# Expert rounds scaled by their gates: two of four in one DVE instruction each, ACT the others, with new order tables

## The chip, the cores and the metric

One Trainium2 chip, all 8 cores, one launch. Each core runs the same program on 4 of the 32 sequences and no core waits for another. The metric is the device time of the slowest core in microseconds (us), the median of the runs. The profile shows the slowest core of one execution. The engines are PE (TensorE; PEld is its weight load), DVE (VectorE), ACT (ScalarE), POOL (GpSimd) and SP, which issues the DMAs.

## The reference

A network of two layers on `x` of 32 sequences x 256 tokens x 128 channels, everything in float32. Eight blocks are added to `x` in turn: grouped attention with a tanh cap (a), a low-rank mixture (f1), full attention (b), the low-rank mixture again (f2), a delta-rule recurrence (d, s, r), a mixing block (g1), a gated recurrence with a short convolution (h) and the mixing block again (g2). The change is in the mixing block, which runs twice:

```python
h = _rmsnorm(x, gamma1)
q = (h @ Wq + bq).reshape(b, t, H, HD)                       # 16 heads of 8
kv = ((h @ Wdown + bdown) @ Wup + bup).reshape(b, t, H, 2 * HD)
k, v = jnp.split(kv, 2, axis=-1)
att = jax.nn.softmax(jnp.einsum('bthd,btgd->bthg', q, k) / np.sqrt(HD), axis=-1)   # heads against heads, per token
out = jnp.einsum('bthg,btgd->bthd', att, v).reshape(b, t, D)
x = x + (out @ Wo + bo)
h2 = _rmsnorm(x, gamma2)
gate = jax.nn.softmax(h2 @ Wg + bg, axis=-1)                 # 8 experts
combined = jnp.einsum('btd,edf,bte->btf', h2, We, gate)
return x + combined
```

## The kernel before

A core treats its 4 sequences as 4 lanes, 0 to 3. Each lane has its own SBUF buffers (`bands`, `arena`, `x`, `x1`, `VX`, `small`, `stat`, all numbered by lane) and two of the eight PSUM banks. Every block is written once per engine as a generator of steps, and a step ends at a `yield`. The order of the four lanes' steps on an engine is a string of digits in the table `ORDER`: the digit is the lane whose next step the engine issues. So the order within a lane is fixed by the code, and the tables set only how the lanes are interleaved on each of the five engines. Engines work strictly in this order and wait on semaphores; a step whose input is late holds all that stands behind it on its engine.

The mixing block (`g_layer`), per lane, in order: a norm (PE L337, L340, ACT and DVE), the small projections (PE L1119, L1123, L1132), the scores of heads against heads on DVE (L1104 twice, then the reductions L1231, L1233, L1235 and L1236), an exponential on ACT (L1188), normalisation on DVE (L1239 to L1241), the weighted values on DVE (L1110, then L1249 which adds two halves, once for each of the two token tiles), a transposing sum on PE with the identity (L1141), the copy of it (ACT L1191), the output projection (PE L1146), the residual (DVE L1253), a second norm (ACT L349, PE L340, ACT L353 and L354, DVE L377), the gate logits (PE L1151) and their softmax (DVE L1262 to L1265, ACT L1196, DVE L1268 to L1270).

Then come the experts, in 4 rounds. A round r is one token tile of 128 tokens (r // 2) and four of the eight experts (r % 2). PE computes 128 tokens x 4 experts x 128 channels into the lane's second bank (L1161, one bank of 512 floats). ACT reads the bank in four instructions of 128 x 128, each multiplied by one column of the gates, a number per token (L1204), and writes `bands`. PE then sums the four blocks into the lane's first bank by matmuls with the identity (L1177). There is only one bank for the rounds, so PE may issue round r only when round r - 1 has been scaled. In PE's code the experts of round r stand ahead of the sum of round r - 1. In g2, the last block, the sum is made the other way round (block as the weights, giving tokens on the partitions), with `x` itself added by a matmul at each token tile (L1172), and ACT copies the result out (L1372) for the store.

```python
for n in range(4):
    expert = 4 * r + n
    ins = e.activation(gated[:, r, n, :], ps[:, BANK + 1, n * P:(n + 1) * P], ACT.Identity, bias=ZERO,
                       scale=small[:, 3, expert:expert + 1])
ins.then_inc(sem(L + "gated"), 1)
```

With 4 lanes and two mixing blocks there are 32 rounds and 128 of these ACT instructions.

Of the kernel before, what the change touches and what calls it, by code (L numbers as in the profile page):

```python
# [46 lines left out]
RING = 8  # L47
HALVED = (0, 1)
# [35 lines left out]
def once(names):  # L84
# [6 lines left out]
    pe=("00013213102021312203012123013320000010101200000012003123000000210312101000010112112312210001011132122200"  # L91
        "12123011222132221311111332001333310210232022021100131033133233132221132123323300000300302300030000203111"
        "10231103110213012102113031001120000020310230003030101010001033101310011111221221022112112102202122120120"
        "21113230330312330123031332323323120302101322220031130002132323122232213231323331132132221333233223111132"
        "33000023320002030332300203000230200020132000223010101310302130231201212303113111311001011333131122121121"
        "11221220120123211313223200332332032202323322320232013203231212033032123331303232023030301033103103103111"
        "10010112012122212133330310210211322002022223222331133212333300331131222002330033303211021121002232133000"
        "013331111221102220123213233232223231323233233333"),
    act=("00011213210233102320011030212122330030003010100210012010210300120120120101231231221100312312012311223230"
        "10123003132001100112323331301012233312312223320030302302020330000002132301010310111130013111110010101022"  # L100
        "02102120220010203010120301103023232323231231123113113121111332231302022333221323322222332221002300322032"
        "00333330333323201111113113000100002222221022031333113330001213011100030100112000200212303210201332101211"
        "2111123133220131231313223222032012202220333333330333012220123310131231113021222223232332031333233"),
    dve=("01320102001302010021210001110010111313322222222333332333030001001000000011101011011101100000101012121111"
        "10000101020000000000202212012020221312311112111313332112233311311131232322223223333333330222222030222222"
        "02200220222000020330333033333333130313133003300111111111010100000000010100100001100220211110111111211110"
        "21011210121322222330021020000300203330320203323310330021132222122012332222213312212102022122101021331033"
        "11031303103333332300330330313122003211211321123232021122301123011232100002100223331332233333123232230312"
        "12131212013212122322030000333231333313023030101111302222222200330033312033311101002000002022312101213113"
        "1303133121110220201010210033331222322312112121311223223332323233332332222322233333333"),  # L110
    pool=("132000112233000011002201012121311232332233001313000020021001331111112223232233223333"),
    sp=("00010112212233330000111101222233332300000011111122222233333302101233"))
# [44 lines left out]
    act_gated=[("g1_gated", 2 * TT), ("g2_gated", 2 * TT)],  # L157
# [11 lines left out]
def build(nc, x_in, weights, columns, rows, consts, out):  # L169
# [11 lines left out]
    with ctx:  # L181
# [60 lines left out]
        def lane_of(lane):  # L242
# [852 lines left out]
            def g_layer(e, eng, L, ready):  # L1095
# [19 lines left out]
                if eng == "pe":  # L1115
# [36 lines left out]
                    ins.then_inc(sem(L + "logits"), 1)  # L1152
                    for r in range(2 * TT + 1):
                        yield 40 + 1.5 * r
                        if r < 2 * TT:
                            t, quad = divmod(r, 2)
                            if r == 0:
                                e.wait_ge(*after(L + "e0"))
                            else:
                                e.wait_ge(*after(L + "gated", r))  # L1160
                            e.matmul(ps[:, BANK + 1, :], xn[:, t * P:(t + 1) * P], W("g_e", quad * 4 * P, (quad + 1) * 4 * P), start=True, stop=True)\  # L1161
                                .then_inc(sem(L + "experts"), 1)
                        if r:
                            yield 40 + 1.5 * r
                            if r == 2 * TT:
                                e.wait_ge(*after(L + "gated"))
# [13 lines left out]
                if eng == "act":  # L1180
# [16 lines left out]
                    for r in range(2 * TT):  # L1197
                        yield 41 + 1.5 * r
                        if r == 0:
                            e.wait_ge(*after(L + "gate"))  # L1200
                        e.wait_ge(*after(L + "experts", r + 1))
                        for n in range(4):
# [4 lines that stand above are left out]
                if eng == "dve":  # L1207
# [62 lines left out]
                    e.tensor_tensor(tile(3), tile(2), by_token(stat[:, 2, :]), ALU.mult).then_inc(sem(L + "gate"), 1)  # L1270
                    if L == "g2_":
                        return
# [304 lines left out]
```

## Time and profile before

| | us |
|---|---|
| median of 3 runs | 615.2 (614.38 to 616.54) |
| the profiled execution | 612.62 |
| its span on the slowest core, core 0 | 610.8 |
| spans of the 8 cores | 601.6 to 610.8 |
| busy: PE, DVE, ACT, POOL on core 0 | 471.5, 401.0, 335.8, 120.3 |

Times in the rows are counted from the start of core 0's span. Up to about 120 us ACT and POOL are busiest (block a), up to 260 us PE and DVE (blocks f and b), from 220 to 412 us the recurrence makes PE and DVE wait for each other in small steps, and from 412 us to the end the mixing blocks and block h fill the time. "Idle before, releaser" tells how long the engine stood still before an instruction, and which instruction's end let it go on. The number after a row's x counts instructions as the chip ran them: a float32 matmul of the program runs as two, so L1161 has 64 of them for 32 rounds, and "x8" of L1177 is one round's sum.

### The profile page before, as it was taken

Reading aid. Unit: us, or ns where it says so; the run is one execution under the profiler, and the core shown is the slowest. Engines: PE = TensorE matmul, PEld = TensorE weight load, DVE = VectorE, ACT = ScalarE, POOL = GpSimd, SP = SyncE. Lnnn points to the kernel's source line nnn. Section 1 sums busy time; section 2 is a strip of 40 time slices with the busy share of each in tenths; the row PEclk is TensorE's granted clock in tenths of the full one; section 3 lists DMA queues with packets and bytes.
Section 4 is the critical chain, followed back from the end, with each engine's and each line's share of the span. In section 5 each row is a group of like instructions: output and inputs, shape, how many; then the busy total and the mean of one; then the engine's idle time right before and its main releaser. Section 6 shows DMA issues by size and latency. Waiting matters only on the chain.

```text
span 610.8 us, 15084 instructions; the slowest of 8 cores (601.6 to 610.8 us)
## 1 busy us (share of the span) xinstructions
PE 471.5 (77%) x6520; PEld 304.4 (50%) x6520; DVE 401.0 (66%) x861; ACT 335.8 (55%) x694; POOL 120.3 (20%) x96
## 2 busy tenths in 40 slices
PE   6825788777989888879756787797789786985887
PEld 3412444433634343555543576664466464663765
DVE  4790002758759977562358978639996899969940
ACT  3546999941666488412432120145687887861455
POOL 9923665420354235300000000000000000000000
PEclk9855889978989999975885677599899999696799
DMA  7357000053034110210011110000000000000001
GB/s 195 132 121 138 1 2 2 16 117 78 0 91 104 19 13 10 39 21 2 4 23 19 21 21 3 4 2 1 1 0 2 0 1 1 1 1 0 1 0 35
DMA packets 33870, 18.96 MB, mean 31 GB/s; under 512 B 19148, under 2 KB 32652, under 8 KB 32972
## 3 DMA queue, kind: packets, MB, share of 16 engines
q1 hardware_dynamic: 33804, 18.00, 13.5%
q8 instruction: 51, 0.84, 0.6%
q14 instruction: 15, 0.12, 0.1%
HBM read 11.18 MB, written 6.72 MB: 29 GB/s over the span
## 4 chain that ended last, share of the span: by engine, by line
PE 33%; DVE 33%; ACT 15%; DMA 10%; issue 6%; POOL 1%; SPq 1%; DVEq 0%; ACTq 0%; POOLq 0%
PE ps L897 5%; DVE bands L1104 4%; DVE bands L1110 4%; PE ps L476 4%; PE ps L1141 4%; DMA bands<-q_out 3%; PE ps L1161 3%; PE ps L337 2%; DVE VX L1233 2%; ACT arena L492 2%; PE ps L449 2%; DMA gram_out<-arena 2%; ACT bands L1204 2%; ACT L235 2%; DVE VX L1231 2%
## 5 line engine op out<-in xcount | busy, mean ns | idle before, releaser
L449 PE MATMUL ps<-bands 128*128 128x256 bf16 (+1 forms) x256 | 47.4, 282 | 24.6 <-ACT arena L492 10.6
L1204 ACT ACTIVATE bands<-ps,eps,small 128x128 f32<-128x128 f32 x128 | 48.0, 456 | 31.9 <-PE ps L1161 26.6
L501 ACT ACTIVATE arena<-ps,eps 128x512 f32<-128x512 f32 x64 | 42.7, 683 | 24.2 <-PE ps L449 23.7
L813 POOL TENSOR_TENSOR arena<-arena 128x512 f32<-128x512 f32 x32 | 40.7, 1286 | 75.9 <-ACT arena L501 39.6
L897 PE MATMUL ps<-arena,bands 32*32 32x16 f32 (+1 forms) x1984 | 34.3, 202 | 20.3 <-DVE arena L975 13.6
L1161 PE MATMUL ps<-w_sb,arena 128*128 128x512 f32 x64 | 41.3, 732 | 10.1 <-ACT bands L1204 10.0
L791 DVE TENSOR_REDUCE arena<-ps 128x2 f32<-128x512 f32 x64 | 41.7, 686 | 7.4 <-PE ps L744 7.0
L636 POOL TENSOR_TENSOR arena<-arena,const_sb 128x512 f32<-128x512 f32 x32 | 40.1, 1277 | 31.6 <-ACT arena L499 31.6
L897 PEld LDWEIGHTS ps<-arena,bands 32*32 32x32 f32 x1984 | 27.1, 122 | 37.6 <-issue 18.7
L449 PEld LDWEIGHTS ps<-bands 128*128 128x128 bf16 x256 | 18.0, 102 | 54.2 <-ACT arena L492 20.0
L340 PE MATMUL ps<-arena,const_sb 128*128 128x256 f32 x88 | 32.3, 452 | 13.0 <-ACT arena L349 7.0
L1141 PE MATMUL ps<-const_sb,bands 128*128 128x128 f32 x256 | 39.2, 313 | 3.6 <-DVE bands L1249 3.6
L1141 PEld LDWEIGHTS ps<-const_sb,bands 128*128 128x128 f32 x256 | 37.1, 223 | 8.5 <-DVE bands L1249 6.2
L1104 DVE TENSOR_TENSOR bands<-arena,ps 128x2048 f32<-128x2048 f32 x16 | 35.9, 2282 | 5.8 <-PE ps L1132 5.8
L476 PE MATMUL ps<-arena,VX 128*32 128x256 f32 (+1 forms) x512 | 38.4, 402 | 1.1 <-POOL arena L813 0.6
L1110 DVE TENSOR_TENSOR bands<-VX,ps 128x2048 f32<-128x2048 f32 x16 | 36.5, 2283 | 0.3
L492 ACT ACTIVATE arena<-ps 128x384 f32<-128x384 f32 x64 | 27.7, 513 | 11.4 <-PE ps L449 11.3
L744 PE MATMUL ps<-bands 128*128 128x256 bf16 x128 | 25.5, 299 | 8.6 <-DMA bands<-q_out 4.4
L514 DVE TENSOR_TENSOR arena<-ps,arena 128x256 f32<-128x256 f32 x8 | 3.4, 419 | 42.5 <-ACT arena L509 42.5
L897 PE MATMUL ps<-bands 32*32 32x32 f32 (+1 forms) x1504 | 25.4, 226 | 7.4 <-issue 3.9
L337 PE MATMUL ps<-x,const_sb 128*128 128x256 f32 x64 | 24.4, 469 | 7.1 <-DVE x L1275 3.1
L897 PEld LDWEIGHTS ps<-bands 32*32 32x32 f32 x1504 | 22.1, 129 | 12.5 <-issue 11.3
(268 smaller groups left out, 1033.3 us busy)
## 6 DMA issues: line engine op xcount, KB each, us to landing
bands<-q_out SPq DMA_DIRECT2D x8, 384.0 KB, 6.3
w_sb<-weights_dram SPq DMA_DIRECT2D x1, 2284.0 KB, 18.3
q_out<-arena SPq DMA_DIRECT2D x8, 192.0 KB, 2.7
bands<-k_out SPq DMA_DIRECT2D x4, 384.0 KB, 5.6
const_sb<-consts_dram SPq DMA_DIRECT2D x1, 1360.0 KB, 9.7
q_out<-arena SPq DMA_DIRECT2D x8, 128.0 KB, 2.3
k_out<-arena SPq DMA_DIRECT2D x4, 192.0 KB, 2.2
x<-x_dram_in SPq DMA_DIRECT2D x4, 128.0 KB, 3.5
```

The lines of the kernel that those rows point to most:

```text
L449: ins = pe.matmul(ps[:, BANK, t * SEQ:(t + 1) * SEQ - lo], KX[:, hk, t * P:(t + 1) * P], QX[:, h, lo:SEQ], start=True, stop=True)
L476: ins = pe.matmul(ps[STRIP * g:STRIP * (g + 1), BANK + 1, (where - 2) * SEQ + lo:(where - 1) * SEQ], lhs, rhs, start=(i == 0 and t == 0 an ...
L501: act.activation(PR[:, n % RING, 0:width], scores, ACT.Exp, scale=scale, bias=ZERO)\
L636: e.tensor_tensor(v, v, tri, ALU.mult).then_inc(sem("a_masked"), 1)
L791: e.tensor_reduce(neg_max[:, :, n], ps[:, BANK + n % 2, :].rearrange("p (t k) -> p t k", t=TT), AX_X, ALU.max, negate=True).then_inc(sem(" ...
L813: e.tensor_tensor(PS[:, s:s + 2, :], PR[:, n:n + 2, 0:SEQ], PR[:, n:n + 2, SEQ:2 * SEQ], ALU.add)\
L897: ins = pe.matmul(out[two], lhs[two], rhs[two], skip_group_check=True, **flags)
L1104: return eng_.tensor_tensor(products[t].rearrange("p (h g d) -> p h g d", h=HEADS, g=HEADS), q_tok[:, t].unsqueeze(2).broadcast_to([P, HEA ...
L1110: return eng_.tensor_tensor(products[t].rearrange("p (g h d) -> p g h d", g=HEADS, h=HEADS), scores[:, t].rearrange("p h g -> p g h").unsq ...
L1141: ins = e.matmul(half(1)[:, t * P:(t + 1) * P], products[t][:, n * P:(n + 1) * P], K("ident"), start=(t == 0 and n == 0), stop=(n == sums ...
L1161: e.matmul(ps[:, BANK + 1, :], xn[:, t * P:(t + 1) * P], W("g_e", quad * 4 * P, (quad + 1) * 4 * P), start=True, stop=True)\
L1204: ins = e.activation(gated[:, r, n, :], ps[:, BANK + 1, n * P:(n + 1) * P], ACT.Identity, bias=ZERO, scale=small[:, 3, expert:expert + 1])
```

## The change

In both mixing blocks, rounds 1 and 3 of each lane are scaled by DVE, in one instruction of 128 x 512 each: the bank is read as 4 experts x 128, the four gates are broadcast along the 128. ACT keeps rounds 0 and 2, still four instructions each. A new semaphore counts DVE's rounds, and PE waits for the engine that scaled the round before. DVE's two new steps stand behind its gate softmax, ahead of the final addition to `x`. All five order tables are new: they differ from the first block on, not only in the mixing blocks. Of the tables one line stands here for all.

```diff
+GATED_ON_DVE = (1, 3)
...
 ORDER = dict(
-    pe=("00013213102021312203012123013320000010101200000012003123000000210312101000010112112312210001011132122200"
+    pe=("01010123230011232200110313222330300001010100000012012030000001230120111000101012123123100001111122222300"
...
-    act_gated=[("g1_gated", 2 * TT), ("g2_gated", 2 * TT)],
+    act_gated=[("g1_gated", 2 * TT - len(GATED_ON_DVE)), ("g2_gated", 2 * TT - len(GATED_ON_DVE))],
+    dve_gated=[("g1_scaled", len(GATED_ON_DVE)), ("g2_scaled", len(GATED_ON_DVE))],
...
+                    def wait_gated(r):
+                        on_dve = sum(i <= r for i in GATED_ON_DVE)
+                        if r in GATED_ON_DVE:
+                            e.wait_ge(*after(L + "scaled", on_dve))
+                        else:
+                            e.wait_ge(*after(L + "gated", r + 1 - on_dve))
+
                     for r in range(2 * TT + 1):
...
-                                e.wait_ge(*after(L + "gated", r))
+                                wait_gated(r - 1)
...
                             if r == 2 * TT:
-                                e.wait_ge(*after(L + "gated"))
+                                wait_gated(r - 1)
...
                     for r in range(2 * TT):
+                        if r in GATED_ON_DVE:
+                            continue
                         yield 41 + 1.5 * r
-                        if r == 0:
+                        if r == min(set(range(2 * TT)) - set(GATED_ON_DVE)):
                             e.wait_ge(*after(L + "gate"))
...
+                    for k, r in enumerate(GATED_ON_DVE):
+                        yield 41 + 1.5 * r
+                        if k == 0:
+                            e.wait_ge(*after(L + "gate"))
+                        e.wait_ge(*after(L + "experts", r + 1))
+                        e.tensor_tensor(gated[:, r, :, :], ps[:, BANK + 1, :].rearrange("p (e f) -> p e f", e=4),
+                                        small[:, 3, 4 * r:4 * r + 4].unsqueeze(2).broadcast_to([P, 4, P]), ALU.mult).then_inc(sem(L + "scaled"), 1)
```

Every line number behind the first block shifts. In the rows below of the changed kernel L1170 is the experts' matmul (L1161 before), L1186 the sum of a round (L1177), L1181 the addition of `x` (L1172), L1143 the transposing sum of block g (L1141), L1148 the output projection (L1146), L342 and L1153 the norm's mean and the logits (L340, L1151); on DVE L1106, L1112, L1242, L1244, L1246 and L1260 are L1104, L1110, L1231, L1233, L1235 and L1249. A number behind a buffer is its lane.

Place 1, PE near the end of the program (g2, lanes 2 and 3), before:

```order
L1141 MATMUL ps<-const_sb,bands_3 128x128 x4
L1151 MATMUL ps<-w_sb,arena_2 128x8 x2
L1141 MATMUL ps<-const_sb,bands_3 128x128 x4
L1161 MATMUL ps<-w_sb,arena_2 128x512
L1141 MATMUL ps<-const_sb,bands_3 128x128 x8
L1161 MATMUL ps<-w_sb,arena_2 128x512
L1146 MATMUL ps<-arena_3,w_sb 128x256
L1172 MATMUL ps<-const_sb,x_2 128x128
L1177 MATMUL ps<-bands_2,const_sb 128x128 x4
L1161 MATMUL ps<-w_sb,arena_2 128x512
L1177 MATMUL ps<-bands_2,const_sb 128x128 x4
L340 MATMUL ps<-arena_3,const_sb 128x256
```

The same stretch of PE in the changed kernel:

```order
L1153 MATMUL ps<-w_sb,arena_2 128x8 x2
L1143 MATMUL ps<-const_sb,bands_3 128x128 x12
L1170 MATMUL ps<-w_sb,arena_2 128x512
L1143 MATMUL ps<-const_sb,bands_3 128x128 x4
L1170 MATMUL ps<-w_sb,arena_2 128x512
L1181 MATMUL ps<-const_sb,x_2 128x128
L1186 MATMUL ps<-bands_2,const_sb 128x128 x4
L1170 MATMUL ps<-w_sb,arena_2 128x512
L1186 MATMUL ps<-bands_2,const_sb 128x128 x4
L1148 MATMUL ps<-arena_3,w_sb 128x256
L1170 MATMUL ps<-w_sb,arena_2 128x512
L342 MATMUL ps<-arena_3,const_sb 128x256
```

Lane 3's output projection stood behind two rounds' experts of lane 2; now it stands behind three of them and two of the sums, and lane 2's first round has moved behind a part of lane 3's transposing sum.

Place 2, DVE in g2, from lane 3's scores on, before:

```order
L1104 TENSOR_TENSOR bands_3<-arena_3,ps 128x2048 x2
L1231 TENSOR_REDUCE VX_3<-bands_3 128x256
L1233 TENSOR_REDUCE VX_3<-bands_3 128x256
L1249 TENSOR_TENSOR bands_2<-bands_2 128x1024
L1235 TENSOR_REDUCE small_3<-VX_3 128x32
L1110 TENSOR_TENSOR bands_2<-VX_2,ps 128x2048
```

and now:

```order
L1106 TENSOR_TENSOR bands_3<-arena_3,ps 128x2048 x2
L1287 TENSOR_TENSOR bands_1<-ps,small_1 128x512
L1260 TENSOR_TENSOR bands_2<-bands_2 128x1024
L1112 TENSOR_TENSOR bands_2<-VX_2,ps 128x2048
L1242 TENSOR_REDUCE VX_3<-bands_3 128x256
L1260 TENSOR_TENSOR bands_2<-bands_2 128x1024
L1244 TENSOR_REDUCE VX_3<-bands_3 128x256
L1287 TENSOR_TENSOR bands_1<-ps,small_1 128x512
```

Lane 1's two rounds (L1287) now stand among the large DVE instructions of lanes 2 and 3.

## Rows read from the trace of the kernel before

**Rows 1.** The page: busy tenths in 40 slices, and shares of the critical chain.
```profile
DVE  4790002758759977562358978639996899969940
ACT  3546999941666488412432120145687887861455
...
PEclk9855889978989999975885677599899999696799
...
PE 33%; DVE 33%; ACT 15%; DMA 10%; issue 6%; POOL 1%; SPq 1%; DVEq 0%; ACTq 0%; POOLq 0%
```
**Rows 2.** Core 0 by stage: busy us (instructions) per engine, clock, DMA, GB/s.
```profile
412.00:460.00 48.00, 36.91 (x226) 25.61 (x224) 45.85 (x56) 32.44 (x69) 0.00 (x0) 0.93 0.00 1
460.00:482.00 22.00, 19.66 (x102) 14.14 (x102) 14.33 (x31) 18.99 (x43) 0.00 (x0) 1.00 0.00 1
482.00:543.00 61.00, 47.63 (x224) 35.09 (x225) 54.31 (x79) 47.24 (x95) 0.00 (x0) 0.89 0.00 1
543.00:586.00 43.00, 31.75 (x149) 23.15 (x148) 41.58 (x46) 15.58 (x40) 0.00 (x0) 0.80 0.00 0
586.00:611.00 25.00, 19.83 (x117) 14.56 (x116) 2.38 (x10) 15.09 (x41) 0.00 (x0) 1.00 0.08 22
```
**Rows 3.** Groups by line and form: count, busy us, mean ns, idle before, releasers.
```profile
L1204 ACT ACTIVATE bands<-ps,eps,small 128x128 f32<-128x128 f32 x128 | 48.0, 456 | 31.9 <-PE ps L1161 26.6 <-DVE small L1270 5.3
...
L1110 DVE TENSOR_TENSOR bands<-VX,ps 128x2048 f32<-128x2048 f32 x16 | 36.5, 2283 | 0.3
...
L1231 DVE TENSOR_REDUCE VX<-bands 128x256 f32<-128x2048 f32 x8 | 18.2, 2280 | 0.1
...
L1241 DVE TENSOR_TENSOR VX<-VX,small 128x512 f32<-128x512 f32 x8 | 5.5, 691 | 0.2
...
L949 DVE TENSOR_TENSOR arena<-arena 128x512 f32<-128x512 f32 x4 | 4.0, 1011 | 0.1
```
**Rows 4.** Timeline: start, us, engine, instruction [idle before <-releaser], gaps of DVE.
```profile
413.48 4.49 DVE L1104 TENSOR_TENSOR bands<-arena,ps 128x2048 f32<-128x2048 f32 x2 [1.37 <-PE ps L1132]
...
469.28 1.49 ACT L1204 ACTIVATE bands<-ps,eps,small 128x128 f32<-128x128 f32 x4
...
470.65 0.52 ACT L366 ACTIVATE arena<-arena,eps 128x256 f32<-128x256 f32 x1
...
471.20 0.48 DVE L377 SCALAR_TENSOR_TENSOR arena<-ps,col_sb,arena 128x256 f32<-128x256 f32 x1 [2.75 <-ACT arena L366]
...
476.72 4.49 DVE L1104 TENSOR_TENSOR bands<-arena,ps 128x2048 f32<-128x2048 f32 x2 [2.02 <-PE ps L1132]
...
538.48 0.48 DVE L1253 SCALAR_TENSOR_TENSOR x<-ps,col_sb,x 128x256 f32<-128x256 f32 x1 [2.43 <-PE ps L1146]
```
**Rows 5.** Timeline of the end, from DVE's last large instruction on.
```profile
584.35 1.22 DVE L1249 TENSOR_TENSOR bands<-bands 128x1024 f32<-128x1024 f32 x1
...
585.62 2.05 PE L1141 MATMUL ps<-const_sb,bands 128*128 128x128 f32 x16
...
588.61 0.59 PE L1146 MATMUL ps<-arena,w_sb 128*128 128x256 f32 x2
...
595.90 0.32 ACT L1196 ACTIVATE small<-small,eps 128x16 f32<-128x16 f32 x1
...
596.88 0.38 PE L1172 MATMUL ps<-const_sb,x 128*128 128x128 f32 x2
...
597.10 1.06 PE L1177 MATMUL ps<-bands,const_sb 128*128 128x128 f32 x8
597.14 1.50 ACT L1204 ACTIVATE bands<-ps,eps,small 128x128 f32<-128x128 f32 x4 [0.54 <-PE ps L1161]
...
598.70 1.12 PE L1161 MATMUL ps<-w_sb,arena 128*128 128x512 f32 x2 [0.54 <-ACT bands L1204]
...
599.87 1.50 ACT L1204 ACTIVATE bands<-ps,eps,small 128x128 f32<-128x128 f32 x4 [1.22 <-PE ps L1161]
...
608.06 0.38 ACT L1372 ACTIVATE x<-ps 128x256 f32<-128x256 f32 x1 [1.25 <-PE ps L1177]
```

More of the change, by code:

```diff
@@ L90 @@
 ORDER = dict(
-    pe=("00013213102021312203012123013320000010101200000012003123000000210312101000010112112312210001011132122200"
[L92 to L110, printed above, removed]
@@ L111 @@
-    pool=("132000112233000011002201012121311232332233001313000020021001331111112223232233223333"),
-    sp=("00010112212233330000111101222233332300000011111122222233333302101233"))
+    pe=("01010123230011232200110313222330300001010100000012012030000001230120111000101012123123100001111122222300"
+        "12301231111123333222223111123232323322223333322223001212330120330303331122001230121123233112213320000000"
+        "00000000003113113011301110110112012101000010033012230212001001022120212021200101011122120010111210131032"
+        "31032311321310302331233123132332220210320201231002302213212300020302312213223333131232211312333332131213"
+        "11333223300200233200230032200320000330102010202132012003010301030110311033111101310131313101131012210122"
+        "12121221221221122012333302323323202332220233202332302312303131230233313022302301000033310310301330032112"
+        "11111222010102011213323131220223012301222302030233223313331132232211310330000323320321022102113001003013"
+        "000133131112121211212223332322223232223333333333"),
@@ new lines @@
+    act=("01010123001123232200110331012222333030000010101000120101203001201201201012312312313100123201231231123322"
+        "23232323233301012230012330012102011223301012123233311322030303000000100101013101010130111100121102102012"
+        "02202112232020102310103020030123102302300233131132211311313121312132132200332122322233222332221233300320"
+        "03333303330003211111011133100200222020221203313311230313003101223102010120000000120231111203303011011231"
+        "312122311012322123232222232001332303202333333230010131313023111231222223233323333"),
@@ new lines @@
+    dve=("01230101230020101001013010100121212112022323232322333333300010200120000000121010012212111212222012010203"
+        "00301011222312131321000001001001001003200032032032032032311311111111111111312131312322322322222232333322"
+        "22222000333333030033330303030303031333010100101110011111100101100020000010202000101000211222021212112121"
+        "11111111211101230133220020302323300333330000301022300222202222201222223322212120031133111110011113301133"
+        "01332303032330313132330323030300112001230122312123121321111231212123202333030300232300003333220232321230"
+        "31212021212123310123123130200300132313333123232023211111222000203230023333013330213101201223220300110001"
+        "03101230233123321012111110221030102303030202312021321311213121223122323133233332323232222232333333333"),
@@ L114 @@
+    pool=("012300112233000011002210013311221133222233330011220000100133001111211222322322333333"),
+    sp=("00010112212323330000111122022133332300001011011122222233333300112233"))
 PE_ONCE = """
```

## Prediction, made before the changed kernel had run

> **What bounds the kernel now.** I read the busy tenths first, then a table by stage, the groups by line, the gaps of DVE, and last the timeline of the end. In the tenths DVE stands at 9 in most slices from the 27th to the 38th (about 400 to 580 us) and at 4 and 0 in the last two, while ACT changes between 1 and 8 [rows 1]. The shares of the critical chain are even, PE 33%, DVE 33%, ACT 15% [rows 1]: no engine bounds the whole, so the change must be read by stage. It acts from the first mixing block on. By stage, DVE is busy for 45.85 + 14.33 + 54.31 + 41.58 = 156.1 of the 174 us from 412 to 586, 90%; PE for 135.9, 78%; ACT for 114.3, 66% [rows 2]. So there DVE is the bound, with 17.9 us of gaps. After 586 us DVE has nearly nothing to do (2.4 of 25 us), and PE and ACT alternate: PE 19.8, ACT 15.1 [rows 2]. Two regimes, then: a stretch in which a DVE instruction costs its length, and an end in which it is free but PE and ACT are chained.
>
> **Where the rounds stand on the path.** All 128 gate instructions of ACT take 48.0 us by the profile's count [rows 3], but four of them that follow each other take 1.50 us, not 4 x 0.456, since they overlap [rows 5]. 32 rounds cost ACT 48 us of its time. ACT waited 26.6 us for the experts' matmuls ahead of them [rows 3], so ACT is as often the one that waits.
>
> **Part 1, ACT gives up 16 rounds.** 16 x 1.50 = 24 us of ACT's work go. Where ACT is 66% busy that alone is worth nothing; it counts where an ACT step on which DVE waits stood behind a round. I see two such places. At 471.20 DVE had idled 2.75 us for a norm step of ACT that started at 470.65, just when a round of 1.49 us from 469.28 was through [rows 4]. At 476.72 DVE had idled 2.02 us for small projections of the same lane, and at 538.48 2.43 us for an output projection [rows 4]. These three are 7.2 us of the 17.9.
>
> **Part 2, DVE takes them.** One instruction each, 128 x 512 in float32 from PSUM with the gates broadcast. No row shows this form. From below: the 128 x 2048 product with a PSUM operand takes 2283 ns, a quarter of which is 0.57 us; from above, the dearest 128 x 512 product in the trace, 1011 ns. The nearest form is L1241, a 128 x 512 product with a broadcast factor, 691 ns [rows 3]. I take 0.69 us, so 16 x 0.69 = 11.0 us (9.1 to 16.2). By the order, one of the 16 stands ahead of lane 2's first scores, where DVE waits for the recurrence, 11 stand between them and DVE's last large instruction, and 4 behind that. So the bound stretch takes in 11 x 0.69 = 7.6 us (6.3 to 11.1). The second place of the order shows such a piece: lane 1's two rounds among large instructions of lanes 2 and 3, without a gap to fill.
>
> PSUM as the source adds nothing that the rows show: a reduction of 2048 elements from SBUF takes 2280 ns, a product from PSUM 2283 [rows 3]. The Trainium skill, page "VectorE: DVE Perf Modes", section "The TRN2 errata", gives a DVE operation that reads PSUM a fixed cost of 120 cycles at 0.96 GHz against 58 for one from SBUF. By that an estimate for each round would be 0.065 us more, 0.7 us for the eleven; the rows of the sentence before speak against it.
>
> **Part 3, what the gaps give back.** DVE's work from 412 to 586 us grows to 163.7 us, 94% of the stretch as it was. If all gaps stayed, it would end 7.6 us later; if nearly all of the named 7.2 and 2 of the rest closed, 1.6 us earlier. PE had 78% there and none of its work is taken away; one of the three gaps is owed to it alone (the projection at 538.48), and at 0.80 to 0.93 the granted clock was below full in three of the four stages [rows 2]. And each new DVE round is itself a place where DVE can wait for PE's experts. I take back 5.5 us, about three quarters of the named gaps: DVE's last large instruction ends 7.6 - 5.5 = **2.1 us later** (-1.6 to +7.6).
>
> **Part 4, the end of the program.** T is the end of DVE's last L1249, 584.35 + 1.22 = 585.57. Before, lane 3's transposing sum followed at once, 2.05 us, and its output projection L1146 started at 588.61, T + 3.0; lane 3's first ACT round started at 597.14, T + 11.6; ACT's last copy at 608.06, T + 22.5 [rows 5]. Now follow the changed order of PE, the first place of the order, with these lengths: experts 1.12, half of a transposing sum 1.0, a round's sum 1.06, `x` 0.38 [rows 5]. Half of lane 3's sum (to T + 1.05), experts r0 of lane 2 (2.15), the other half (3.15). ACT scales r0 from 2.15 to 3.65. Experts r1 to 4.8; `x` and the sum of r0, 1.44, to 6.25, under which DVE's 0.69 us lie hidden; experts r2 to 7.35; the sum of r1 to 8.4. Only then comes lane 3's projection: T + 8.4 instead of T + 3.0, **5.4 us later**. From it to lane 3's first round it took 597.14 - 588.61 = 8.5 us; ACT has one round less in the way, PE 2.5 us of sums ahead of the logits instead, and I take 7.3 (7.0 to 8.5). Then four rounds and the copy, 10.9 us before.
>
> Here lies the point on which the change's own worth turns. A round took 599.87 - 597.14 = 2.73 us, experts and ACT in turn [rows 5]. With DVE's 0.69 for ACT's 1.50 one would think of 0.8 us saved, twice in a lane. But PE's code has the sum of round r - 1 between the experts of round r and those of round r + 1, so PE is not free before 1.44 us (with `x`) or 1.06 us. ACT's 1.50 covered the sum; DVE's 0.69 leaves it bare. r1 saves 1.50 - 1.44, r3 as little, and I give the rounds 10.5 us. The end is 5.4 - 1.2 - 0.4 = **3.8 us longer** (0 to 4.5; 0 if lane 2 is ahead by then, so that its rounds are through before T).
>
> The Trainium skill, page "PSUM — Partial Sum Buffer", section "Engine vs sequencer instructions", states that matmuls start and complete in program order. By that rule the sum cannot step aside for the experts behind it; were PE free to choose, the rounds would give 1.6 us and not 0.4.
>
> **Part 5, the tables.** They are new from the first block on; for example lane 2's block a now runs beside those of lanes 0 and 1. The same instructions stand there, ACT and POOL bound it up to 120 us, and I find no reason for a sign: 0, with 4 us to either side, about the size of the move that the end makes.
>
> **The sum.** 2.1 + 3.8 + 0 = 5.9 us. The profiled execution took 612.62 us, span 610.8 and 1.8 around it, so it would be 618.5; the median of 615.2 lies 2.6 above that execution, and the forecast goes by the median: 615.2 + 5.9 = **621.1 us**.
>
> **Rivals.** A, faster: freed ACT closes the gaps. ACT's queue was what held the norms of the other lanes, and with 24 us less all of DVE's waits for ACT and for PE behind it shrink: 9 of the 17.9 us go (-1.4 net), lane 2 is through before T, so that the end is 1 us shorter, and the tables give 3: 615.2 - 5.4 = 609.8. For it: the gap at 471.20; against it: DVE's share of 90% and the order at the end. It decides for itself if the 412 to 586 us stretch loses more than 7.6 us of idle time.
>
> B, DVE full: no gap closes, since the waits are PE's, and each round delays a score: 7.6 + 3.8 = 11.4, 626.6 us. For it: PE's clock under 1; against it: gaps that stood behind ACT rounds.
>
> C, no change: the end's 5.4 us is absorbed because DVE ends earlier by as much, or because lane 3 is not the last to be ready: 615.2. The new work would then lie wholly in gaps.
>
> D, the change does not do what it says: the one instruction is no cheaper than the dearest product of its size, 1.01 us, and 11 x 0.32 = 3.5 us more stand in the bound stretch, 624.6. The broadcast product at 691 ns speaks against it [rows 3].
>
> **How the numbers follow.** Forecast, between 617 and 625: 0.47. A 0.26, B 0.11, C 0.12, D 0.04. A measurement of this kernel can tell about 0.3% (1.8 us) from no change. Slower: forecast, B, D, 0.62 less a little that C's spread takes, 0.60; same 0.14; faster 0.26. The range reaches from the middle of A, 609.0, to over B's, 627.5; outside are half of A and a part of B. The forecast's own range is 617 to 625.
>
> **What would show it.** L1287 x16 near 690 ns. DVE busy 412 us, ACT about 312. From lane 2's first scores (413.48 before [rows 4]) to the end of DVE's last L1260: 172 us before, about 174 now. From there to lane 3's L1148 about 8 us, and to the last copy about 26. In the rounds, experts of r2 released by PE's own sum and not by DVE. Wrong if the end is no longer than 25 us, if ACT's rounds were what held DVE everywhere, or if the blocks ahead of 412 us move by more than 4 us.

## The result: 606.2 us, 1.3% faster, and the profile after

| | before | after |
|---|---|---|
| median | 614.79 us (610.87 to 616.54, 4 runs) | 606.16 us (604.49 to 607.85, 4 runs) |
| ratio | | 0.987 (95% interval 0.984 to 0.991) |
| the profiled execution | 612.62 us, span 610.8 | 604.49 us, span 602.7 |

The change is faster by 8.6 us. Later measurements of the kernel before, made beside the experiments, have medians of 612.7 to 613.1 us; against those it is faster by 6.5 to 7. In some executions all cores of one die run slower at a lower clock, whatever the kernel; the medians of the experiments below leave them out. The forecast was 621.1 us and slower, and its range began at 609.0: the time lies below the range, and the sign was wrong.

The page of the changed kernel (span, totals, then the tenths and the chain that answer to [rows 1]; for the experts' part the group by line):

```profile
span 602.7 us, 15033 instructions; the slowest of 8 cores (593.2 to 602.7 us)
PE 465.7 (77%) x6520; PEld 308.1 (51%) x6520; DVE 402.4 (67%) x877; ACT 307.5 (51%) x626; POOL 119.9 (20%) x96
...
DVE  4880000489776756944736989378985979999942
ACT  3558999751374687424151210344398765743232
...
PEclk9956889896699999897765667798989986898889
...
PE 31%; DVE 30%; ACT 17%; DMA 10%; POOL 5%; issue 5%; SPq 2%; DVEq 0%; ACTq 0%; POOLq 0%
...
L1215 ACT ACTIVATE bands<-ps,eps,small 128x128 f32<-128x128 f32 x64 | 24.1, 456 | 35.3 <-PE ps L1170 30.3
```

ACT lost its 64 gate instructions: 64 of 456 ns are left, where [rows 3] has 128. The 16 new rounds on DVE, from the instructions of their line (count, shortest, median and longest ns, first and last start):

```profile
L1287 DVE TENSOR_TENSOR bands<-ps,small x16: 679/688/693, 393.9 to 598.0; 128x512 f32<-128x512 f32 x16
```

688 ns each: the length I took (0.69) is right, 16 of them are 11.0 us. Yet DVE is busy for 402.4 us, 1.4 more than before and not 11. I come back to that.

**Where the 8 us went.** The timeline of the changed kernel, core 0: the end of the recurrence of lanes 0 and 1 (L1095), lane 2's first scores (L1106), and DVE's last large instruction (L1260):

```profile
307.33 0.43 DVE L1095 TENSOR_TENSOR x<-x,arena 128x256 f32<-128x256 f32 x1
...
338.08 0.42 DVE L1095 TENSOR_TENSOR x<-x,arena 128x256 f32<-128x256 f32 x1
...
397.24 4.48 DVE L1106 TENSOR_TENSOR bands<-arena,ps 128x2048 f32<-128x2048 f32 x2 [1.70 <-PE ps L1134]
...
574.89 1.22 DVE L1260 TENSOR_TENSOR bands<-bands 128x1024 f32<-128x1024 f32 x1
```

The same two ends of the recurrence in the timeline of the kernel before:

```profile
304.76 0.42 DVE L1093 TENSOR_TENSOR x<-x,arena 128x256 f32<-128x256 f32 x1
...
355.42 0.43 DVE L1093 TENSOR_TENSOR x<-x,arena 128x256 f32<-128x256 f32 x1
```

Three pieces make the sum. Lane 2's first scores start at 397.24, before at 413.48 [rows 4]: **-16.2 us**. From there to T, the end of DVE's last large instruction, it takes 576.11 - 397.24 = 178.9 us, before 585.57 - 413.48 = 172.1: **+6.8**. From T to the end of the span 26.6 us, before 25.2: **+1.4**. Together -8.0, and the two profiled executions differ by 8.1. So the whole gain, and twice over, comes from ahead of the stretch that I costed. Between lane 0's and lane 1's end of the recurrence there are 30.8 us now and were 50.7.

The stretch itself, each kernel from its first scores of lane 2 to T, core 0 (columns as in [rows 2]); first before, then after:

```profile
413.48:585.57 172.09, 134.05 (x690) 96.75 (x679) 155.59 (x207) 113.32 (x243) 0.00 (x0) 0.89 0.00 1
```

```profile
397.24:576.11 178.87, 136.79 (x718) 102.35 (x710) 161.42 (x219) 99.66 (x206) 0.00 (x0) 0.88 0.01 2
```

DVE has 12 instructions more, 11 of them rounds as I had read from the order, 5.8 us more work, and its idle time is 17.5 us where it was 16.5. No gap closed on balance. The work grew by less than 11 x 0.69 = 7.6 us because records of instructions that follow each other overlap. A round in a full row, core 0 of the changed kernel:

```profile
541.58 0.68 DVE L1287 TENSOR_TENSOR bands<-ps,small 128x512 f32<-128x512 f32 x1
542.18 0.68 DVE L1246 TENSOR_REDUCE small<-VX 128x32 f32<-128x512 f32 x1
```

The next instruction starts 0.60 us behind the start of the round.

### The profile page after: what moved, and what is told of

It reads as the page before. It is cut to its first block, busy times and chain, and to the rows that moved or that the text cites. A ratio compares the mean times of both kernels' runs of the same rounds, so it can differ in the third digit from the quotient of the medians.

```text
span 602.7 us, 15033 instructions; the slowest of 8 cores (593.2 to 602.7 us)
## 1 busy us (share of the span) xinstructions
PE 465.7 (77%) x6520; PEld 308.1 (51%) x6520; DVE 402.4 (67%) x877; ACT 307.5 (51%) x626; POOL 119.9 (20%) x96
## 3 DMA queue, kind: packets, MB, share of 16 engines
q1 hardware_dynamic: 33804, 18.00, 13.5%
## 4 chain that ended last, share of the span: by engine, by line
PE 31%; DVE 30%; ACT 17%; DMA 10%; POOL 5%; issue 5%; SPq 2%; DVEq 0%; ACTq 0%; POOLq 0%
DVE bands L1106 5%; DMA bands<-q_out 4%; PE ps L478 4%; PE ps L899 3%; PE ps L1170 3%; PE ps L1143 3%; DVE bands L1112 3%; ACT arena L494 3%; PE ps L451 3%; PE ps L1186 2%; POOL bands L628 2%; DMA q_out<-arena 2%; DVE VX L1244 2%; DVE VX L1242 2%; ACT L237 2%
## 5 line engine op out<-in xcount | busy, mean ns | idle before, releaser
L1143 PE MATMUL ps<-const_sb,bands 128*128 128x128 f32 x256 | 43.0, 327 | 9.3 <-DVE bands L1260 9.3
L1170 PE MATMUL ps<-w_sb,arena 128*128 128x512 f32 x64 | 36.6, 655 | 14.9 <-ACT bands L1215 7.0
L1143 PEld LDWEIGHTS ps<-const_sb,bands 128*128 128x128 f32 x256 | 39.9, 237 | 13.9 <-DVE bands L1260 11.5
L1215 ACT ACTIVATE bands<-ps,eps,small 128x128 f32<-128x128 f32 x64 | 24.1, 456 | 35.3 <-PE ps L1170 30.3
L1106 DVE TENSOR_TENSOR bands<-arena,ps 128x2048 f32<-128x2048 f32 x16 | 35.8, 2281 | 4.4 <-PE ps L1134 4.4
L478 PE MATMUL ps<-arena,VX 128*32 128x256 f32 (+1 forms) x512 | 34.3, 377 | 3.7 <-POOL arena L815 3.2
L342 PE MATMUL ps<-arena,const_sb 128*128 128x256 f32 x88 | 32.2, 461 | 6.4 <-ACT arena L348 2.9
L1112 DVE TENSOR_TENSOR bands<-VX,ps 128x2048 f32<-128x2048 f32 x16 | 36.5, 2282 | 0.2
L746 PE MATMUL ps<-bands 128*128 128x256 bf16 x128 | 27.2, 318 | 11.7 <-DMA bands<-q_out 7.0
L494 ACT ACTIVATE arena<-ps 128x384 f32<-128x384 f32 x64 | 27.5, 535 | 4.9 <-PE ps L451 4.7
L377 DVE TENSOR_TENSOR arena<-ps,arena 128x256 f32<-128x256 f32 x20 | 8.4, 422 | 32.2 <-ACT arena L356 32.2
L899 PE MATMUL ps<-bands 32*32 32x32 f32 (+1 forms) x1504 | 27.1, 237 | 1.6 <-issue 1.0
L516 DVE TENSOR_TENSOR arena<-ps,arena 128x256 f32<-128x256 f32 x8 | 3.4, 421 | 35.0 <-ACT arena L511 35.0
```

Of the source, the lines that this page charges most:

```text
L478: ins = pe.matmul(ps[STRIP * g:STRIP * (g + 1), BANK + 1, (where - 2) * SEQ + lo:(where - 1) * SEQ], lhs, rhs, start=(i == 0 and t == 0 an ...
L494: act.activation(PR[:, n % RING, 0:width], scores, ACT.Tanh, scale=scale / CAP).then_inc(sem(L + "capped"), 1)
L899: ins = pe.matmul(out[two], lhs[two], rhs[two], skip_group_check=True, **flags)
L1106: return eng_.tensor_tensor(products[t].rearrange("p (h g d) -> p h g d", h=HEADS, g=HEADS), q_tok[:, t].unsqueeze(2).broadcast_to([P, HEA ...
L1112: return eng_.tensor_tensor(products[t].rearrange("p (g h d) -> p g h d", g=HEADS, h=HEADS), scores[:, t].rearrange("p h g -> p g h").unsq ...
L1143: ins = e.matmul(half(1)[:, t * P:(t + 1) * P], products[t][:, n * P:(n + 1) * P], K("ident"), start=(t == 0 and n == 0), stop=(n == sums ...
```

## The experiments

The change has two parts that can be had apart: who scales the rounds, and the tables. Where a kernel has ACT for all rounds under new tables, ACT's two extra steps of a lane stand where the DVE rounds started, and the reverse. In all tables below the numbers are means over the eight cores of each kernel's profile, since `sc2`, the start of lane 2's first scores, scatters from core to core of one kernel with a standard deviation of 1.3 to 3.7 us. Each kernel has one profile. The ratios are against the kernel before as measured beside each experiment, not against the 614.79 of the first line.

| kernel | rounds r1, r3 | tables | sc2 | sc2 to T | T to end | mean span | median | ratio to before |
|---|---|---|---|---|---|---|---|---|
| before | ACT | old | 410.2 | 170.9 | 25.4 | 606.5 | 614.79 | |
| after | DVE | new | 395.9 | 177.5 | 26.8 | 600.2 | 606.16 | 0.987 (0.984 to 0.991) |
| act_newtab | ACT | new | 396.7 | 177.1 | 30.7 | 604.5 | 613.17 | 1.000 (0.996 to 1.003) |
| dve_oldtab | DVE | old | 413.0 | 179.2 | 23.5 | 615.7 | 619.26 | 1.013 (1.008 to 1.018) |
| act_newhead | ACT | new, old from 396 us | 401.5 | 171.7 | 25.2 | 598.4 | 605.80 | 0.989 (0.984 to 0.993) |
| dve_oldhead | DVE | old, new from 412 us | 411.0 | 175.4 | 27.5 | 613.9 | 620.70 | 1.013 (1.009 to 1.017) |

**act_newtab and dve_oldtab: one part at a time.**

```diff
-GATED_ON_DVE = (1, 3)
+GATED_ON_DVE = ()
```

> All 32 rounds on ACT as before, but with the new order tables everywhere; ACT's steps for rounds 1 and 3 are inserted where the DVE rounds of the changed kernel started in time. Theory T (the tables): the changed kernel reached lane 2's first scores 16.2 us earlier by the new order of the blocks ahead, and the DVE rounds gave nothing; then this kernel keeps the 16 us and is at 598 to 607 us, no slower than the changed kernel's 606. Theory R (the rounds): the gain of 8.6 us is owed to the rounds on DVE; then it is lost here, 612 us or more.

```diff
-ORDER: the new tables
+ORDER: the tables before, each DVE round where ACT's stood
```

> Rounds 1 and 3 on DVE, but the order tables of the kernel before; the DVE steps are inserted where ACT's rounds had started in time. Theory T: 11 rounds of 0.69 us stand in a stretch where DVE is 90% busy and few gaps close: 617 to 624 us. Theory R: 606 to 611 us.

The DVE rounds without the tables make the kernel slower by 1.3%; the tables without the rounds change nothing, 1.000, although lane 2 reaches its scores 13.5 us earlier: 6.2 us of that go in the stretch and 5.3 at the end. Each theory was right where it foretold a loss (612 us or more for act_newtab, 617 to 624 for dve_oldtab) and wrong where it foretold that its part alone keeps the gain (598 to 607, 606 to 611). The two parts can't be priced apart. The stretch of dve_oldtab and of act_newtab, core 0:

```profile
410.70:591.66 180.96, 140.45 (x690) 100.84 (x679) 161.89 (x217) 99.31 (x201) 0.00 (x0) 0.85 0.00 1
```

```profile
397.86:575.68 177.82, 136.13 (x718) 102.39 (x710) 155.38 (x208) 115.01 (x250) 0.00 (x0) 0.90 0.01 2
```

Under the old tables the rounds lengthen the stretch by 8.3 us in the mean. On core 0 it is 8.9, with 10 more DVE instructions in it: 6.3 us of work, and idle time of 19.1 us against 16.5, so no gap closed. Under the new ones they cost 0.4: act_newtab's DVE idles for 22.4 us and the changed kernel's for 17.5. The same kind of instruction costs more than its length in one order (8.3 us for ten of 0.69) and nearly nothing in the other. So there is no one price of "a round on DVE"; the order that had made room for them is what costs, 6 us of stretch.

**act_newhead and dve_oldhead: the tables cut in two at the border of the stretch.**

```diff
-ORDER: the new tables, GATED_ON_DVE = (1, 3)
+ORDER: the new tables for steps started before 396 us, the old ones behind; GATED_ON_DVE = ()
```

> All rounds on ACT; the new tables for all that had started before 396 us in the changed kernel's trace, from there on the remaining steps in the order of the tables before. Theory T: the head start of 16 us stays whole, 598 to 603 us. Theory R: within 3 us of the kernel before, 612 to 618 us.

```diff
-ORDER: the new tables
+ORDER: the old tables for steps started before 412.5 us, the new ones behind
```

> Rounds 1 and 3 on DVE; the old tables for all that had started before 412.5 us in the trace of the kernel before, from there on the remaining steps in the order of the new tables. Theory T: the mixing blocks of the changed kernel took 6.8 us more from lane 2's first scores to DVE's last large instruction and 1.4 us more behind it, so about 8 us slower than before: 620 to 625 us. Theory R: 606 to 610 us.

This pair carries the verdict. act_newhead has not one round on DVE and is as fast as the changed kernel, 605.8 against 606.2 us; dve_oldhead has everything of the change but the head of the tables, and is 1.3% slower. Two rows of act_newhead on core 0, lane 2's first scores and the stretch behind them:

```profile
401.18 4.49 DVE L1088 TENSOR_TENSOR bands<-arena,ps 128x2048 f32<-128x2048 f32 x2 [1.85 <-PE ps L1116]
```

```profile
401.18:573.26 172.08, 134.03 (x690) 96.72 (x679) 155.59 (x207) 113.32 (x243) 0.00 (x0) 0.89 0.00 1
```

On core 0 the stretch is that of the kernel before to 0.01 us, shifted 12.3 us forward; in the mean of the cores the shift is 8.7. Shown, then: the gain of the change is the order of the steps ahead of lane 2's first scores. The expectation for act_newhead, that the head start of 16 us stays whole and gives 598 to 603 us, missed all the same. Lane 2's scores start at 401.5 us there and at 395.9 in the changed kernel, so with the old order from 396 us on 5.6 of the 14.3 us do not arrive, and the stretch and the end then give back only 0.6; the changed kernel has all 14.3 and gives back 8.0. Where those 5.6 us go was not followed.

**dve_end: rounds on DVE only where it is idle.** act_newhead's order, with the DVE rounds in the second mixing layer of lanes 2 and 3 alone, near the end of the program.

```diff
+def on_dve_in(L, lane):
+    return GATED_ON_DVE if L == "g2_" and lane >= 2 else ()
...
-                        on_dve = sum(i <= r for i in GATED_ON_DVE)
+                        on_dve = sum(i <= r for i in on_dve_in(L, lane))
```

> The order of act_newhead (new tables up to 396 us, old ones behind), all rounds on ACT but for rounds 1 and 3 of lanes 2 and 3 in the last block, which DVE scales, at a time at which it is idle. If DVE's rounds cost where DVE is full and pay where it is idle, the end behind DVE's last large instruction is 23.5 us as in dve_oldtab and not 25.2, the stretch before it stays at 171 to 173 us, and the kernel is about 2 us faster than act_newhead: 602 to 605 us, below the changed kernel. If rounds on DVE cost at the end too, it is 606 us or more.

**602.41 us, 0.983 (0.980 to 0.986)**: the fastest of all, ahead of both kernels; its slowest run, 604.01 us, is below the fastest of the changed kernel, 604.49. From its page (core 4 is its slowest), and its stretch on core 0:

```profile
span 602.2 us, 15066 instructions; the slowest of 8 cores (589.8 to 602.2 us)
PE 470.3 (78%) x6520; PEld 303.7 (50%) x6520; DVE 392.0 (65%) x865; ACT 325.7 (54%) x674; POOL 119.8 (20%) x96
```

```profile
404.51:576.86 172.35, 133.67 (x690) 96.85 (x679) 155.66 (x207) 113.41 (x243) 0.00 (x0) 0.89 0.00 1
```

The stretch has its old 207 DVE instructions, and T to the end takes 23.6 us instead of act_newhead's 25.2. Four rounds behind T are worth 1.6 us, the same on every core; the mean span is 1.9 us shorter than act_newhead's, the median 3.4, and what is above 1.6 in the median is not explained. SP's last steps stand here in the order of before and in act_newhead in the new one, which moved nothing at the end: 25.4 us before, 25.2 in act_newhead. The rounds in the stretch are worth nothing at best (0.4 us dearer under the new order, 8.3 under the old).

**Which part of the head?** Kernels with ACT for all rounds and the tables changed over at other times; `rx0` and `rx1` are the ends of the recurrence of lanes 0 and 1.

| kernel | new tables | rx0 | rx0 to rx1 | sc2 | mean span | median |
|---|---|---|---|---|---|---|
| before | none | 303.4 | 49.2 | 410.2 | 606.5 | 614.79 |
| act_head128 | 0 to 128 us | 308.1 | 49.7 | 415.6 | 611.9 | 617.59, 1.009 (1.005 to 1.012) |
| act_head235 | 0 to 235 us | 304.8 | 49.6 | 412.6 | 608.4 | 614.58, 1.004 (1.001 to 1.007) |
| act_head290 | 0 to 290 us | 300.0 | 44.6 | 402.1 | 598.6 | 607.18 (one run) |
| act_newhead | 0 to 396 us | 307.5 | 31.2 | 401.5 | 598.4 | 605.80 |
| act_mid | 235 to 396 us | 314.5 | 31.9 | 409.0 | 605.7 | 611.14 (one run) |

```diff
-ORDER: the new tables until 396 us
+ORDER: the new tables until 128 us (act_head128), 235 us (act_head235), 290 us (act_head290), or from 235 to 396 us (act_mid)
```

> All rounds on ACT; the new tables for what had started before 128 us, the old ones behind. By the theory that lane 2 entering block b early (with lanes 0 and 1) is what shortens the recurrence later, lane 2's first scores come 6 us or more earlier than the 410 us that the cores show on average before. By the theory that the order inside the recurrence is the cause, they stay at 408 to 412.

> As before with the change of tables at 235 us, when block b is over for lanes 0 and 1. Lane 2 is 10 us ahead by then in the changed kernel. Early entry: first scores of lane 2 at 396 to 402 us. Order inside the recurrence: 406 to 412 us.

> All rounds on ACT; the new tables for what had started before 290 us, the old ones behind: lane 2 is early, and lane 0's recurrence nearly done. If the order of the recurrences from 290 us on is needed too, lane 1's ends 45 us or more after lane 0's and lane 2's first scores come at 406 us or later; if the state at 290 us is enough, 31 to 36 us and 396 to 402 us.

> The other half: old tables up to 235 us, from there the new ones up to lane 2's first scores, then the old ones; all rounds on ACT. Early entry: nothing gained, 408 to 414 us for lane 2's first scores. Order inside the recurrence: 396 to 402 us, and about 600 to 606 us in all.

The early steps, where one sees lane 2's block beside those of lanes 0 and 1, bring nothing by themselves; taken up to 128 us they cost 5. The order between 235 and 290 us brings the gain, together with what stands ahead of it: from act_head235 to act_head290 lane 2's scores move from 412.6 to 402.1. The new order from 235 to 396 us without the new order ahead of it (act_mid) shortens the distance to 31.9 us as well, but lane 0's recurrence ends 11 us later. So neither theory holds as it was put: early entry alone moves nothing (act_head235), the order inside the recurrence alone as little (act_mid, 409.0, where it had 396 to 402). act_mid, core 0:

```profile
315.68 0.42 DVE L1077 TENSOR_TENSOR x<-x,arena 128x256 f32<-128x256 f32 x1
...
346.25 0.43 DVE L1077 TENSOR_TENSOR x<-x,arena 128x256 f32<-128x256 f32 x1
```

And a short distance is not needed: act_head290 has 44.6 and the same gain in the mean span, for which it and act_mid have one run each and no interval. Which queue of which engine gives it, inside 235 to 290 us, was not found.

**copies_first: one wait as the cause.** Before, lane 1's recurrence copies (L975) stood on DVE behind a step of lane 2 (L929) that waited 4.97 us for a DMA, and PE waited for the copies, in the kernel before:

```profile
306.60 0.19 DVE L975 COPY arena<-ps 128x32 f32<-128x32 f32 x1 [0.41 <-PE ps L897]
...
315.52 0.42 DVE L929 SCALAR_TENSOR_TENSOR arena<-arena,small 128x256 f32<-128x256 f32 x1 [4.97 <-DMA arena<-gram_out]
316.06 0.18 DVE L975 COPY arena<-ps 128x32 f32<-128x32 f32 x1
316.30 0.33 PE L897 MATMUL ps<-arena,bands 32*32 32x32 f32 x8 [4.07 <-DVE arena L975]
```

```diff
-ORDER: DVE, lane 2's step L929, then three copies of lane 1 (L975)
+ORDER: DVE, the three copies of lane 1, then lane 2's step
```

> The kernel before with one thing moved: on DVE the next three copies of lane 1's recurrence stand ahead of lane 2's first instruction on the loaded Gram matrices, for whose DMA DVE had idled 4.97 us at 315.52. If waits of this kind, of DVE in front of another lane's recurrence, make up what the new order saves, lane 1's recurrence ends 3 to 7 us sooner after lane 0's than the 49.2 us of before; what reaches lane 2's first scores is less, 0 to 3 us, as lane 2's own chain is not touched. If the distance stays at 49 us, the cause is another.

612.51 us, 0.997 (0.994 to 1.000); the distance is 51.4 us, not shorter (49.2 before), on core 0 thus:

```profile
303.23 0.43 DVE L1077 TENSOR_TENSOR x<-x,arena 128x256 f32<-128x256 f32 x1
...
356.50 0.43 DVE L1077 TENSOR_TENSOR x<-x,arena 128x256 f32<-128x256 f32 x1
```

The three copies now run inside that wait, of which 1.57 us are left, and it gave nothing that counts: that theory falls.

**lane3_first: the end.** The changed kernel with lane 3's projection, norm and logits moved ahead of lane 2's last two rounds on PE, ACT and DVE, to test Part 4's claim that their place costs 5.4 us.

```diff
-ORDER: PE, lane 2's rounds 2 and 3 ahead of L1148 of lane 3
+ORDER: PE, ACT and DVE, lane 3's L1148, norm and logits ahead of lane 2's rounds 2 and 3
```

> The changed kernel with only the last 12 steps or so of PE, ACT and DVE in another order: lane 3's output projection, norm and logits ahead of lane 2's rounds 2 and 3. By the reading that the new order of the end, and not the rounds on DVE, makes the end longer, the time behind DVE's last large instruction falls from 26.8 us (mean of the cores) to 24 to 25 us, and the kernel to about 604 us. If the rounds themselves set it, it stays within 0.5 us of 26.8.

607.68 us, 0.992 (0.990 to 0.995), and T to the end 27.1 us, not shorter than the changed kernel's 26.8. The timeline of its end, core 0 (L1199 is a round of ACT, L1374 lane 2's copy out):

```profile
589.65 0.17 DVE L1265 TENSOR_TENSOR small<-small,stat 128x16 f32<-128x16 f32 x1
590.48 1.95 PE L1170 MATMUL ps<-bands,const_sb 128*128 128x128 f32 x16
...
592.47 0.39 ACT L1374 ACTIVATE x<-ps 128x256 f32<-128x256 f32 x1 [3.25 <-PE ps L1170]
592.75 1.50 ACT L1199 ACTIVATE bands<-ps,eps,small 128x128 f32<-128x128 f32 x4
```

Lane 3's gates were ready at 589.82, but ACT stood at lane 2's copy for another 2.9 us, having idled 3.25 ahead of it; the time won on PE was lost in ACT's queue. Whether the copy behind lane 3's first round would have paid was not tried. By the expectation, a time that stays within 0.5 us of 26.8 meant that the rounds set the end; the timeline shows another reason, so this run decides neither.

## Why the prediction was wrong

**The step that failed: Part 5, "I find no reason for a sign: 0, with 4 us to either side".** It measured -14.3 us (mean of cores, 410.2 to 395.9). The error of the sum, with the sizes of core 0, is -16.2 here, +4.7 in Part 3, -2.4 in Part 4: -13.9, where the prediction of the profiled execution was 618.5 and it took 604.5. I had costed the new instructions one by one and given the larger part of the diff, the tables, no working: they had been read only from 412 us on. My own list of what would prove me wrong named it ("if the blocks ahead of 412 us move by more than 4 us"). That "the same instructions stand there" was no reason for 0: act_newhead, with nothing new but their order, starts lane 2's scores 8.7 us sooner and is as fast as the changed kernel. Which step of the new order does it, between 235 and 290 us and with the new order ahead of it, stays open.

**Part 1, misread in one point.** It names "two such places" of an ACT step held by a round and lists three gaps, of which by [rows 4] only the one at 471.20 was ended by ACT; the other two waited for PE.

**Part 2, right in the length.** 688 ns against 0.69 us. The Trainium skill's fixed cost of 120 cycles for a read of PSUM against 58 ("VectorE: DVE Perf Modes", section "The TRN2 errata") would have made a round an estimated 0.065 us dearer than the same size from SBUF; 688 ns from PSUM against 691 from SBUF [rows 3] does not show it, and the measurement decides.

**Part 3, mis-sized.** +2.1 predicted (-1.6 to +7.6), +6.8 measured on core 0 and +6.6 in the mean, inside its bounds but near the upper. "I take back 5.5 us" did not happen against the kernel before: idle time rose by 1.0 us, and only the smaller work, 5.8 us where I had added 7.6, kept the miss at 4.7. And the cause within it is not the one that I gave: by the four kernels with both parts mixed (before, after, act_newtab, dve_oldtab) the new order lengthens the stretch by 6.2 us with ACT's rounds, and DVE's rounds add 0.4 to that. There the move did take back 4.9 us of idle time (22.4 to 17.5), close to my 5.5, but the new order had first added 5.9 (16.5 to 22.4). Under the old order, from whose gaps I had reasoned, the rounds add 8.3, which is rival B's claim for the stretch.

**Part 4, the chain was right, its size too large.** +3.8 predicted (0 to 4.5), +1.4 measured. The timeline of the changed kernel at the end, which answers to [rows 5]:

```profile
583.89 0.60 PE L1148 MATMUL ps<-arena,w_sb 128*128 128x256 f32 x2
...
590.57 1.51 ACT L1215 ACTIVATE bands<-ps,eps,small 128x128 f32<-128x128 f32 x4 [0.94 <-PE ps L1170]
592.13 0.30 PEld L1170 LDWEIGHTS ps<-w_sb,arena 128*128 128x128 f32 x2 [2.49 <-ACT bands L1215]
592.13 1.12 PE L1170 MATMUL ps<-w_sb,arena 128*128 128x512 f32 x2 [1.66 <-ACT bands L1215]
...
593.09 0.38 PE L1181 MATMUL ps<-const_sb,x 128*128 128x128 f32 x2
...
593.21 0.97 PEld L1186 LDWEIGHTS ps<-bands,const_sb 128*128 128x128 f32 x8
593.32 1.06 PE L1186 MATMUL ps<-bands,const_sb 128*128 128x128 f32 x8
593.36 0.69 DVE L1287 TENSOR_TENSOR bands<-ps,small 128x512 f32<-128x512 f32 x1 [3.12 <-PE ps L1170]
594.11 0.30 PEld L1170 LDWEIGHTS ps<-w_sb,arena 128*128 128x128 f32 x2
594.21 1.03 PE L1170 MATMUL ps<-w_sb,arena 128*128 128x512 f32 x2
...
600.00 0.38 ACT L1390 ACTIVATE x<-ps 128x256 f32<-128x256 f32 x1 [3.22 <-PE ps L1186]
```

Lane 3's projection starts at T + 7.8 (predicted 8.4), its first ACT round 6.7 us later (predicted 7.3, before 8.5), and from there to the last copy it takes 9.4 (predicted 10.5, before 10.9). Before, the experts of lane 3's r1 started at 598.70 [rows 5] and those of r2, from the timeline of that end, here:

```profile
601.42 1.12 PE L1161 MATMUL ps<-w_sb,arena 128*128 128x512 f32 x2 [0.48 <-ACT bands L1204]
```

That is 2.72 us from start to start with ACT's round, for which PE waited. With DVE's it is 594.21 - 592.13 = 2.08: the round saves 0.64 us and not the 0.06 of the prediction. The mechanism was right. "DVE's 0.69 leaves it bare" holds: the rows of PE and PEld at 594.11 and 594.21 have no idle time before them. The eight weight loads of the sum start 0.11 us apart (0.97 us for eight that take 0.19 each), a ninth would have been due at 594.10, and the experts' came at 594.11, while DVE had ended at 594.05. So PE's own work set the pace, by a few hundredths of a us. What was mis-sized is the length of that work. I had added PE's recorded lengths, 1.12 + 0.38 + 1.06 = 2.56, though `x` at 593.09 starts 0.16 before the experts' end, and from there to the next experts it takes 1.12 and not 1.44: matmuls that follow each other overlap in these records. The Trainium skill's rule that matmuls start and complete in program order ("PSUM — Partial Sum Buffer", section "Engine vs sequencer instructions") is kept, the sum starts ahead of the experts of r2; it does not make their lengths add. By the tables of experiments the rounds on DVE are worth 1.9 us at the end under the old order (25.4 to 23.5) and 3.9 under the new (30.7 to 26.8), where I had 0.4 for a lane; the new order costs 5.3 or 3.3 there, which is my 5.4 for the moved projection in size, but lane3_first, the one test of that place, won nothing.

**The rivals.** A had the sign and nearly the time (609.8), by another mechanism: its point of decision was a stretch that loses over 7.6 us of idle time, and it lost none. B's claim for the stretch holds under the old tables (8.3 us against its 7.6), its claim for the end does not: dve_oldtab's is 1.9 us shorter, not 3.8 longer. C and D are out: 8.6 us, and 688 ns. That 24 us less on ACT alone are worth nothing to DVE (Part 1) was not tested by itself, as the same edit loads DVE: with it DVE's idle time in the stretch fell by 4.9 us under the new tables and rose by 2.6 under the old, on core 0.

Of the totals, DVE at 402.4 us (I had 412) and ACT at 307.5 (312) were off for two more reasons, below.

## What to carry to other kernels

When an edit comes with a new order of work, cost the order as a part of its own, from the first place where it differs, and measure the two apart: here each alone gave nothing or a loss, and the gain was in the half of the order ahead of the edit. Moving an operation to another engine can cost more than its length where that engine is full (8.3 us for ten rounds under one order, 0.4 for eleven under the other) and pays where it is idle, so choose it by stage (dve_end) and not for the whole program. Between engines that alternate, take times from start to start, not sums of recorded lengths.

## What was not expected of the hardware

**A cast on DVE can wait for POOL.** DVE's busy time changes with the order of the same instructions. Both kernels have these eight casts (groups by form; count, busy us, mean ns, idle before), first in the kernel before, then in the changed one:

```profile
L384 DVE CAST arena<-arena 128x256 bf16<-128x256 f32 x8 | 7.5, 935 | 0.2
```

```profile
L386 DVE CAST arena<-arena 128x256 bf16<-128x256 f32 x8 | 4.6, 576 | 0.0
```

These are means over very unequal lengths. On core 0 four of the eight take 0.28 to 0.29 us in either kernel; the others take 0.69, 1.26, 1.38 and 2.98 us before, and 0.55, 0.59, 0.75 and 1.58 now. The longest one before, with what POOL did beside it, and a short one of the changed kernel:

```profile
25.81 3.51 POOL L626 MEMSET bands<- 64x4096 f32 x1
...
26.50 2.98 DVE L384 CAST arena<-arena 128x256 bf16<-128x256 f32 x1
```

```profile
125.49 0.28 DVE L386 CAST arena<-arena 128x256 bf16<-128x256 f32 x1
```

POOL's instruction ends at 29.32 and the cast at 29.48. In the traces of all 13 kernels, 8 cores each, 375 of the 832 casts are longer than 0.31 us, and 374 of these end 0.15 us behind the end of a POOL instruction that had begun before them. 94 others are short although POOL was at work when they began, so not every POOL instruction holds a cast; which ones do was not tested.

With all rounds on ACT, DVE is busy for 401.0 us in the slowest core of the kernel before and for 391.9 in that of act_newtab, with 861 instructions each:

```profile
PE 475.0 (78%) x6520; PEld 313.1 (51%) x6520; DVE 391.9 (64%) x861; ACT 331.2 (54%) x690; POOL 119.5 (20%) x96
```

That is why the 11.0 us of new rounds hardly show in DVE's total. The casts are about 3 of these 9 us; the rest, in other DVE instructions, was not taken apart. The shorter busy time is not by itself what the head gained. act_head235 has most of it, from its page:

```profile
PE 468.7 (77%) x6520; PEld 303.5 (50%) x6520; DVE 393.5 (65%) x861; ACT 331.5 (54%) x690; POOL 119.7 (20%) x96
```

and its lane 2 reaches its scores at 412.6 us, no earlier than before.

**The order on ACT sets how often it loads a table.** Groups by line and form, first before, then the changed kernel:

```profile
L235 ACT ACT_TABLE_LOAD x19 | 24.4, 1283 | 1.9 <-PEq L1570 0.8 <-PE ps L1295 0.6 <-PE ps L449 0.3
```

```profile
L237 ACT ACT_TABLE_LOAD x15 | 19.2, 1283 | 3.1 <-PE ps L342 1.2 <-PEq L1588 0.7 <-PE ps L451 0.6
```

The program loads a table when ACT's next function is of another set than its last. The new order needs 4 loads fewer, 5.1 us of ACT, all of them ahead of 131 us (7 there, 11 before). That is most of why ACT's total is below the 312 that I had. act_head128 has only 15 loads too and is slower than the kernel before, so this is not by itself the gain either.
